# A sum over many-hot rows: the batch in 16 groups of 128 rows, slabs of 40 chunks

### Which function is being tuned?

```python
def _multihot_emb(idx_int, W):            # idx 0/1, int32
    x = idx_int.astype(jnp.float32)
    emb = jnp.einsum('bv,ev->be', x, W)   # e = 64
    return emb / jnp.sum(x, axis=1, keepdims=True)
rate_emb = emb_rate[rate_idx]
genre_emb = _multihot_emb(genre_idx, W_genre)           # 2048 x 25
director_emb = _multihot_emb(director_idx, W_director)  # 2048 x 2186
actors_emb = _multihot_emb(actors_idx, W_actor)         # 2048 x 8030
feats = jnp.concatenate((rate_emb, genre_emb, director_emb, actors_emb), axis=1)
return jnp.einsum('bf,ef->be', feats, W_lin) + b_lin
```

### What does the change do?

The batch is cut into 16 groups of 128 rows. A slab holds 40 chunks by 128 batch columns, comes in one transfer (its rows are 20 KB in HBM), and there are two slabs per group and 32 in all; the ring has 8 buffers. The slab before the last comes in two halves, the last in five parts. Director and genre sums share a PSUM bank, the actor sums have one of their own, each twice. Scaling and adding are one fused instruction on 64 columns. The output stays in SBUF until two stores write it, 15 groups and then one. The matmuls of the rates come after slab 0 (before: after four slabs).

```diff
-NQ = 4
-COLS = BATCH // NQ
+NB = 16
...
-SLAB = 8
+SLAB = 40
...
-RING = SLABS
-WORDS = SLAB * COLS // 2
-LAST_PARTS = [(0, 4), (4, 6), (6, 7), (7, 8)]
+RING = 8
+WORDS = SLAB * P // 2
+LAST_PARTS = [(0, 12), (12, 24), (24, 32), (32, 36), (36, 40)]
...
-            for q in range(NQ):
-                sp.wait_ge(merged, 3 * q + 3)
-                sp.dma_start(rows(q), out_sb[:, q % 2, :, :]).then_inc(out_done[q], 16)
+            rows = out.rearrange("(p b) e -> p b e", b=NB)
+            for i, (lo, hi) in enumerate(((0, NB - 1), (NB - 1, NB))):
+                sp.wait_ge(dg_merged, 2 * hi)
+                sp.wait_ge(act_merged, hi)
+                sp.dma_start(rows[:, lo:hi], out_sb[:, lo:hi, :]).then_inc(out_done[i], 16)
...
             def load(n):
-                for h in range(2):
-                    nc.gpsimd.dma_start(ring[:, n % RING, h * HALF * COLS:(h + 1) * HALF * COLS], x_stream[n, h]
-                                        ).then_inc(landed[n % RING][h], 16)
+                nc.gpsimd.dma_start(ring[:, n % RING, :], x_stream[n]).then_inc(landed[n % RING], 16)
...
+            act.wait_ge(last_landed[0], 16)
+            look(0, part_bits(0))
+            act.wait_ge(folded, 4)
+            look(1, seen[:, 0:FOLD].bitcast(U16))
+            act.wait_ge(last_landed[3], 16)
+            look(2, part_bits(3))
+            act.wait_ge(parts_step, 5)
+            look(3, seen[:, FOLD:2 * FOLD].bitcast(U16))
...
-                nc.vector.tensor_tensor(term[:, :, :], sums[:, :, :], inv[:, :, :].broadcast_to([P, TILES, E]),
-                                        ALU.mult).then_inc(scaled, 1)
...
-                nc.vector.tensor_tensor(out_sb[:, q % 2, :, :], so_far, term[:, :, :], ALU.add).then_inc(merged, 1)
+                nc.vector.scalar_tensor_tensor(out_sb[:, q, :], sums_act[:, 0, :], inv_act[:, :], out_sb[:, q, :],
+                                               ALU.mult, ALU.add).then_inc(act_merged, 1)
...
+            for q in range(NB - 1):
+                check(2 * q)
+                if q >= 1:
+                    add_act(q - 1)
+                add_dirgen(q)
+                check(2 * q + 1)
...
+            dve.wait_ge(last_landed[4], 16)
+            dve.wait_ge(parts_step, 4)
+            nc.vector.tensor_tensor(gathered, gathered, words(4, 0), ALU.bitwise_or).then_inc(parts_step, 1)
+            add_act(NB - 1)
...
-                    if q == 0 and s == 3:
+                    if n == 0:
                         pe.wait_ge(onehot_ready, 1)
                         pe.wait_ge(table_ready, 1)
...
-    x = columns(x).reshape(SLABS, 2, HALF, P, NQ, COLS).transpose(4, 0, 1, 3, 2, 5)
-    stream = np.ascontiguousarray(x).reshape(TOTAL, 2, P, HALF * COLS)
+    x = columns(x).reshape(SLABS, SLAB, P, NB, P).transpose(3, 0, 2, 1, 4)
+    stream = np.ascontiguousarray(x).reshape(TOTAL, P, SLAB * P)
```

More of the change, by code:

```diff
@@ L18 @@
 BATCH = 2048
-NQ = 4
-COLS = BATCH // NQ
-TILES = COLS // P
+NB = 16
+PER_P = BATCH // P
+assert NB == PER_P
 DIR_CHUNKS = DIRECTORS // P
@@ L28 @@
 CHUNKS = DIR_CHUNKS + 1 + ACT_CHUNKS
-SLAB = 8
+SLAB = 40
 HALF = SLAB // 2
 SLABS = CHUNKS // SLAB
-TOTAL = NQ * SLABS
+TOTAL = NB * SLABS
 SHARED = DIR_CHUNKS
-assert CHUNKS % SLAB == 0 and ACT_TAIL <= GENRE_AT and GENRE_AT + GENRES <= P and DIR_CHUNKS == 2 * SLAB + 1
+assert CHUNKS % SLAB == 0 and ACT_TAIL <= GENRE_AT and GENRE_AT + GENRES <= P and SHARED < HALF
 W_DIRTAIL, W_STREAM, W_GENRE = 0, 1, CHUNKS + 1
@@ L54 @@
 ONE_BITS = 0x3F80
-DIR, GEN, ACTR = 0, 1, 2
 REGION = 256
@@ L86, in rec_head @@
         emb_t = small_sb[0:E, at + 2 * E:at + 2 * E + RATES]
[L87 to L91, removed]
+        inv_dg, inv_act = sb("inv_dg", [P, 2, 1], F32), sb("inv_act", [P, 1], F32)
+        sums_dg, sums_act = sb("sums_dg", [P, 2, E], F32), sb("sums_act", [P, 1, E], F32)
+        rate_terms = sb("rate_terms", [P, NB, E], F32)
+        out_sb = sb("out_sb", [P, NB, E], F32)
         seen = sb("seen", [P, WORDS], U32)
-        junk = sb("junk", [P, 4 * COLS], BF16)
+        junk = sb("junk", [P, 12 * P], BF16)
         worst = sb("worst", [P, 4], F32)
@@ L104, in rec_head, with slots @@
         wide_fixed = ring_words[:, 2, 0:2 * (E + 1)].bitcast(F32).rearrange("p (s e) -> p s e", e=E + 1)
-        wide_tail_raw = ring_words[0:DIR_TAIL, 3, 0:COLS]
+        wide_tail_raw = ring_words[0:DIR_TAIL, 3, 0:P]
         wide_tail = wide_tail_raw.bitcast(F32)
[L108 to L113, removed]
+        spare = [bank(f"products{i}", [P, GROUP, E]) for i in range(2)]
+        rates_ps = bank("rates", [P, NB, E])
+        dg = [bank(f"dirgen{i}", [P, 2, REGION]) for i in range(2)]
+        acts = [bank(f"acts{i}", [P, 2, REGION]) for i in range(2)]
+        def slots(region):
+            return region[:, :, :].rearrange("p t (a e) -> p (t a) e", e=E)
+        product_banks = [spare[0], spare[1], rates_ps[:, 0:GROUP, :], rates_ps[:, GROUP:2 * GROUP, :],
+                         slots(acts[1]), slots(dg[1]), slots(acts[0]), slots(dg[0])]
+        landed = [sem(f"x_landed_{r}") for r in range(RING)]
+        next_landed = [sem(f"x_next_to_last_landed_{h}") for h in range(2)]
         last_landed = [sem(f"x_last_landed_{i}") for i in range(len(LAST_PARTS))]
@@ L123, in rec_head @@
         rate_mm, rate_ready = sem("rate_mm"), sem("rate_terms_ready")
-        group_mm = sem("group_mm")
-        inverted, summed, scaled, merged = sem("inverted"), sem("summed"), sem("scaled"), sem("merged")
-        out_done = [sem(f"out_done_{q}") for q in range(NQ)]
+        dg_mm, act_mm = sem("dirgen_mm"), sem("act_mm")
+        dg_inverted, dg_summed, dg_merged = sem("dirgen_inverted"), sem("dirgen_summed"), sem("dirgen_merged")
+        act_inverted, act_summed, act_merged = sem("act_inverted"), sem("act_summed"), sem("act_merged")
+        out_done = [sem(f"out_done_{i}") for i in range(2)]
         excess, verdict_mm, verdict = sem("excess"), sem("verdict_mm"), sem("verdict")
@@ L156, in _ @@
             sp.wait_ge(verdict, 1)
             is_wide = sp.value_load(wide[0:1, 0:1], min_val=0, max_val=1)
-            for q in range(NQ):
-                sp.wait_ge(out_done[q], 16)
-            halves = x_stream.rearrange("n h p c -> (n h) p c")
+            for i in range(2):
+                sp.wait_ge(out_done[i], 16)
             with sp.If(is_wide == 1):
-                with sp.Fori(0, NQ) as q:
+                with sp.Fori(0, NB) as q:
                     sp.wait_ge(wide_merged, past(3 * q))
[L164 to L169, removed]
+                    sp.dma_start(wide_tail_raw, x_dirtail[:, bass.ds(q * P, P)]).then_inc(wide_tail_landed, 16)
+                    with sp.Fori(0, SLABS) as s:
+                        slab = sp.snap(q * SLABS + s)
+                        with sp.Fori(0, SLAB) as j:
+                            sp.wait_ge(wide_used, slab * SLAB + j + 1)
+                            sp.dma_start(wide_raw, x_stream[bass.ds(slab, 1), :, bass.ds(j * P, P)].rearrange("s p n -> (s p) n")
@@ L170, in _ @@
                                          ).then_inc(wide_landed, 16)
                     sp.wait_ge(wide_merged, past(3 * q + 3))
-                    sp.dma_start(rows(q), out_sb[:, 0, :, :]).then_inc(wide_stored, 16)
+                    sp.dma_start(rows[:, bass.ds(q, 1)], out_sb[:, 0:1, :]).then_inc(wide_stored, 16)
                     sp.wait_ge(wide_stored, 16 * q + 16)
@@ L189, in wait_free @@
                 q, s = divmod(n - RING, SLABS)
[L190 to L193, removed]
+                pool.wait_ge(act_mm if s == SLABS - 1 else used, q + 1)
                 pool.wait_ge(checked, n - RING + 1)
-            for n in range(RING, TOTAL - 1):
+            for n in range(RING, TOTAL - 2):
                 wait_free(n)
                 load(n)
+            wait_free(TOTAL - 2)
+            for h in range(2):
+                nc.gpsimd.dma_start(ring[:, RING - 2, h * HALF * P:(h + 1) * HALF * P],
+                                    x_stream[TOTAL - 2, :, h * HALF * P:(h + 1) * HALF * P]).then_inc(next_landed[h], 16)
             wait_free(TOTAL - 1)
             for i, (lo, hi) in enumerate(LAST_PARTS):
-                h, at = lo // HALF, lo % HALF
-                nc.gpsimd.dma_start(ring[:, RING - 1, lo * COLS:hi * COLS], x_stream[TOTAL - 1, h, :, at * COLS:(at + hi - lo) * COLS]
+                nc.gpsimd.dma_start(ring[:, RING - 1, lo * P:hi * P], x_stream[TOTAL - 1, :, lo * P:hi * P]
                                     ).then_inc(last_landed[i], 16)
@@ L219, in _, with look, part_bits @@
             act.wait_ge(rate_mm, 1)
-            nc.scalar.copy(rate_terms[:, :, :], acts[1][:, :, :].rearrange("p t (a e) -> p (t a) e", e=E)).then_inc(rate_ready, 1)
-            def look(part):
+            nc.scalar.copy(rate_terms[:, :, :], rates_ps[:, :, :]).then_inc(rate_ready, 1)
+            def look(i, bits):
+                if i:
+                    act.wait_ge(excess, i)
```

(151 more changed lines are left out.)

64 lines of the change are left out of this document (21 added, 43 removed).

### Where does the old version spend its time?

How to read it: one execution, slowest core, us unless ns; L and a number is a source line. 1 busy time by engine, 2 the same in 40 slices (tenths; PEclk the granted TensorE clock), 3 DMA queues, 4 the chain that set the end, 5 groups by cost and what they waited for, 6 DMA issues and landing times.

```text
span 215.7 us, 3313 instructions
## 1 busy us (share of the span) xinstructions
PE 142.5 (66%) x1436; PEld 125.8 (58%) x1436; DVE 139.3 (65%) x130; ACT 18.8 (9%) x32; POOL 44.4 (21%) x88
## 2 busy tenths in 40 slices
PE   0749799999775656665566665566665665566662
PEld 0649799999664545554455554455554455455561
DVE  6408999999998448855545547745553844674484
ACT  2317710100000000000000000000000000000035
POOL 7930000242343111111112222111113000000000
PEclk9967999679999999999999999999999999999997
DMA  6999999999999999999999999999999999999970
GB/s 188 369 255 214 213 213 217 210 216 213 214 212 215 217 219 213 214 211 215 212 215 213 216 218 214 212 215 214 211 217 210 216 220 213 213 216 210 218 144 24
DMA packets 12874, 45.72 MB, mean 212 GB/s; under 512 B 1452, under 2 KB 2220, under 8 KB 12726
## 3 DMA queue, kind: packets, MB, share of 16 engines
q0 software_dynamic: 11840, 41.99, 97.2%
q1 hardware_dynamic: 1020, 3.53, 4.5%
HBM read 86.97 MB, written 0.52 MB: 406 GB/s over the span
## 4 chain that ended last, share of the span: by engine, by line
DMA 68%; DVE 22%; issue 3%; PE 2%; ACT 2%; POOL 0%; SPq 0%; DVEq 0%; ACTq 0%; POOLq 0%
DMA ring<-x_stream 63%; DVE seen L318 13%; DMA w<-w_pairs 6%; DVE w_rest L266 2%; DVE w_parts L257 2%; ACT junk L226 2%; PE acts L400 2%; DVE onehot L279 1%; PE gens L400 1%; DVE sums L294 1%; DVE rate_i L281 1%; DVE seen L288 1%; ACT junk L237 1%; DVE rate_i L277 1%; DVE onehot L274 1%
## 5 line engine op out<-in xcount | busy, mean ns | idle before, releaser
L318 DVE TENSOR_TENSOR seen<-seen,ring 128x2048 uint32<-128x2048 uint32 x39 | 89.4, 2292 | 60.1 <-DMA ring<-x_stream 59.1
L379 PE MATMUL acts<-w_parts,ring 128*128 128x193 bf16 x1008 | 96.0, 251 | 44.6 <-DMA ring<-x_stream 44.6
L379 PEld LDWEIGHTS acts<-w_parts,ring 128*128 128x128 bf16 x1008 | 83.9, 99 | 56.0 <-DMA ring<-x_stream 55.5
L180 POOL DMA_DIRECT2D ring<-x_stream x78 | 41.5, 552 | 116.5 <-DVE seen L318 112.6
L379 PE MATMUL dirs<-w_parts,ring 128*128 128x193 bf16 x272 | 25.5, 247 | 13.5 <-DMA ring<-x_stream 13.5
L379 PEld LDWEIGHTS dirs<-w_parts,ring 128*128 128x128 bf16 x272 | 21.9, 97 | 17.1 <-DMA ring<-x_stream 16.9
L226 ACT ACTIVATE junk<-ring,minus_one 128x512 bf16<-128x512 uint16 (+1 forms) x3 | 3.4, 1149 | 166.4 <-DMA ring<-x_stream 166.3
L400 PE MATMUL acts<-small_sb,w 128*128 128x128 f32 x50 | 9.1, 358 | 4.5 <-DMA w<-w_pairs 4.5
L400 PEld LDWEIGHTS acts<-small_sb,w 128*128 128x128 f32 x50 | 8.5, 267 | 4.9 <-DMA w<-w_pairs 4.6
L266 DVE TENSOR_TENSOR w_rest<-acts,w_parts 128x512 f32<-128x512 f32 (+1 forms) x7 | 4.4, 635 | 8.7 <-ACT w_parts L214 8.4
L257 DVE TENSOR_TENSOR w_parts<-w_rest,w_parts 128x512 bf16<-128x512 f32 (+1 forms) x11 | 7.0, 646 | 0.0
(11 more groups left out here) (49 smaller groups left out, 48.7 us busy)
## 6 DMA issues: line engine op xcount, KB each, us to landing
ring<-x_stream POOLq DMA_DIRECT2D x79, 512.0 KB, 44.2
w<-w_pairs SPq DMA_DIRECT2D x1, 2048.0 KB, 12.1
w<-w_pairs SPq DMA_DIRECT2D x1, 576.0 KB, 4.1
out<-out_sb SPq DMA_DIRECT2D x4, 128.0 KB, 7.0
small_sb<-small SPq DMA_DIRECT2D x1, 259.0 KB, 4.2
ring<-x_stream POOLq DMA_DIRECT2D x1, 256.0 KB, 46.0
ring<-x_stream POOLq DMA_DIRECT2D x2, 128.0 KB, 46.2
rate_i<-rate SPq DMA_DIRECT2D x1, 48.0 KB
```

The costliest lines, as they stand in the source:

```text
L180: nc.gpsimd.dma_start(ring[:, n % RING, h * HALF * COLS:(h + 1) * HALF * COLS], x_stream[n, h]).then_inc(landed[n % RING][h], 16)
L318: nc.vector.tensor_tensor(seen[:, :], seen[:, :], ring[:, n % RING, :].bitcast(U32), ALU.bitwise_or).then_inc(checked, 1)
L379: return nc.tensor.matmul(region[:, t, 0:MOVING], entries, w_parts[0:rows, slot, 0:MOVING], start=start and t % 2 == 0, stop=stop, skip_gr ...
```

### How fast was the old version?

| what | before |
|---|---|
| median of 3 runs | 217.06 us (217.01 to 217.6) |
| the profiled execution, its own time | 217.34 us |
| its span | 215.7 us |
| TensorE busy with matmuls | 142.5 us, 66% |
| VectorE busy | 139.3 us, 65% |
| ScalarE busy | 18.8 us, 9% |
| mean granted TensorE clock | 0.963 |
| packets of the queue that loads x | 11840, 41.99 MB |
| HBM read | 86.97 MB |

### What was predicted before the run?

The prediction took the stream of x, with DMA engines full, to bound the kernel. From 217.06 it took 0.8 for fewer packets and 0.9 at the end, added 0.2 for the large store: 215.5 us, between 213.4 and 217.2.

### What happened to the run time?

Change in run time: -1.5%.

| what | before | after |
|---|---|---|
| median | 217.09 us (217.01 to 217.6) | 213.86 us (213.65 to 214.03) |
| span of the profiled execution | 215.7 us | 212.2 us |
| last piece of x landed (TensorE's last wait ends) | 210.75 | 208.77 |
| end of the verdict | 213.79 | 210.45 |
| packets of the queue that loads x | 11840 | 5360 |

The ratio is 0.9847, with a 95% interval of 0.9835 to 0.9859: 3.2 us less. The forecast was 215.5 us with a range of 213.4 to 217.2. The direction was right and the time lies in the range, but the gain is twice the 1.6 us forecast. The two profiled executions took 217.34 and 214.03 us; their spans differ by 3.5 us where the medians differ by 3.2.

A forecast was written before the change was run, and what follows sets the result against it.

The forecast's parts named there:

- The load of x bounds the kernel, and cheaper sums inside it save nothing: Whole stream: DMA engines full in nearly every slice, TensorE and VectorE idle beside it; half-slab waits make 197 of 216 us.
- Fewer packets save 0.8 us, 2.2 at most: Stream of x: 16 more packets cost 0.09 us, about 376 per engine go; 2.2 us at most, 0.8 taken.
- After the last landing 2.1 us are left in place of 3.04: Kernel's end: a small OR, a look at 512 values, a smaller sum and the verdict take 2.1 us, saving 0.9.
- The large store costs 0.2 us in the stream: Stream of x: the one large store puts some 100 KB more into it, plus 0.2 us.
- The strongest way to slower: Kernel's start: 20 KB rows delay the weights, first buffers come free after the ring runs dry; 4 us gap, 219.5; slower 0.13.

### Why the gain was twice the forecast

The change cuts the batch into 16 groups, loads x in slabs of 1280 KB with rows of 20 KB, and makes the last sums and looks smaller. It took the kernel from 217.09 to 213.86 us.

**The main cause, 2.0 of the 3.5 us of the span, is that x comes in fewer and larger packets and fewer transfers.** The kernel is bound by its load of x, and the last piece of x landed at 208.77 in place of 210.75 us. A packet is one row of a transfer; each of the 16 DMA engines moves 8 of the 128 rows. With the rows of 30 of the changed kernel's 32 slabs cut into four pieces, and nothing else changed, it took 216.35 us and 6.16 us per slab in place of 6.08: about 3.5 ns for each packet of a DMA engine. With each of these slabs also cut into four transfers it took 217.82: 16 ns for each transfer, or 12 to 21 by the intervals of the two ratios. The change takes the packets of an engine from 656 (79 x 8 + 24) to 296 (37 x 8), 360 less, and the transfers from 82 to 37. 360 x 3.5 ns + 45 x 16 ns = 1.3 + 0.7 = 2.0 us, which is what the trace shows. The prices also give the difference between the two kernels' steady streams, from which they were not taken: for 1280 KB the kernel before needs 12 packets and 1.5 transfers more, 0.066 us, and took 6.145 us for 6.077. Both streams also have some longer gaps between landings after 130 us, whose cause no run shows; they come to about 1 us in each kernel and cancel. The kernel before, with whole slabs as its only change, took 215.53 us as a median of ten runs, four of which took 216.6 to 217.0; in the profiled one, of 215.67 us, the last whole slab landed 1.75 us earlier, where the prices give 39 x (8 x 3.5 + 16) ns = 1.7 us.

**The other 1.5 us lie behind the last landing**, where ScalarE's last look, VectorE's last sum and the last store all became smaller. These were told apart only in part: no run shortened them all in the kernel before.

Point by point, for the forecast:

- *The load of x bounds the kernel, and cheaper sums inside it save nothing.* This held. The busy time of VectorE even grew (139.3 to 146.3 us) and that of TensorE too (142.5 to 152.6 us, with the same 1436 matmuls at a lower clock), while the kernel became faster, and the prices of packets and transfers account for the whole shift of the last landing.
- *Fewer packets save 0.8 us, 2.2 at most.* **This is the step that failed: the term of the stream was too small, 0.8 us where 2.0 were measured.** The prediction read a price off one place: a last half-slab that came in 24 packets per engine in place of 8 took 0.09 us longer. By the prices found, its 16 packets and two transfers more are 0.056 + 0.032 = 0.088 us, so the reading was good. What failed is the step after it, which took 0.8 us of a bound of 2.2 with no row that speaks for a discount. Two slips in the bound itself are small beside this: the change removes 360 packets per engine and not 376, and 376 x 0.09 / 16 is 2.1. That the bound also came near is partly luck, as it put the transfers' share down to packets (0.09 / 16 = 5.6 ns each, where 3.5 was measured).
- *After the last landing 2.1 us are left in place of 3.04.* The mechanism held, and the saving was larger than forecast: 1.7 us are left, 1.4 saved in place of 0.9. On ScalarE no backlog was left, the last look began 0.46 us after the landing; on VectorE the last sum took 0.8 us (209.32 to 210.12) where it had been 2.0. With only the last sum of the kernel before cut to a quarter, the store left 1.11 us earlier and the kernel gained 0.25 us, as ScalarE's last look held the verdict: two paths ended nearly together there, and a large gain needed both shorter.
- *The large store costs 0.2 us in the stream.* A store does hold the load of x up, but the large one did so no more than the three stores of 128 KB that it replaces. In the kernel before, the second such store was issued at 119.66 us, and the two half-slabs that landed next after 122.75 took 5.34 us together where 4.92 is usual; the other two inner stores cost 0.43 and 0.46 us in the same way, 1.3 us in all.

```profile
122.75 0.51 PE L379 MATMUL dirs<-w_parts,ring 128*128 128x193 bf16 x4 [0.94 <-DMA ring<-x_stream]
...
125.56 1.51 PE L379 MATMUL acts<-w_parts,ring 128*128 128x193 bf16 x16 [0.96 <-DMA ring<-x_stream]
128.09 1.51 PE L379 MATMUL acts<-w_parts,ring 128*128 128x193 bf16 x16 [1.02 <-DMA ring<-x_stream]
```

  In the changed kernel the last slab took 7.49 us, from 201.28 to 208.77, with the store of 480 KB beside it. With four stores of 128 KB in the changed kernel no store fell there, and the last slab took 6.25 us, from 202.50 to 208.75. So the large store cost 1.2 us. The two lines, of the changed kernel and of the one with four stores:

```profile
201.28 3.04 PE L421 MATMUL acts<-w_parts,ring 128*128 128x193 bf16 x32 [0.47 <-DMA ring<-x_stream]
```

```profile
202.50 3.05 PE L421 MATMUL acts<-w_parts,ring 128*128 128x193 bf16 x32 [0.47 <-DMA ring<-x_stream]
```

  The kernel with four stores took 0.8 us longer, 214.62. The last and exposed store was larger, 2.44 us from its issue to the end of the span in place of 2.0, and in the trace it went out 0.26 us later, which may have another cause. The forecast left this path out: in the kernel before, the same stretch took 2.36 us.
- *The strongest way to slower: larger packets of x delay the weights, and the ring runs dry.* The first half came true: the weights landed after 15.8 us in place of 12.1, and with x in pieces of 5 KB after 10.8. The first buffer was loaded again at 44.70 in place of 40.48 us, and with the pieces of 5 KB at 38.99. But the ring did not run dry, as this answer on 40 to 60 us of the changed kernel shows (columns: stretch, busy us and count of PE, PEld, DVE, ACT and POOL, clock, DMA share, GB/s):

```profile
40.00:60.00 20.00, 19.85 (x157) 18.97 (x158) 15.26 (x18) 1.01 (x1) 1.59 (x3) 0.73 1.03 217
```

The price of a packet has the size that a rule gives in the Trainium skill, "DMA: Bandwidth & Descriptors", section "Why small descriptors are slow (HBM only)": a fixed overhead of about three cycles per packet inside the DMA engine. With the fabric's 850 MHz from the page's section "Where 436 GB/s comes from", an estimate from that page is 3.5 ns. This case's runs show 3.4 to 3.7 ns; they show the size of the price and not what it is made of. By that rule the overhead is the same for a packet of any size, and here it was still to be had with rows of 8 KB.

The weights' transfer grew from 10.8 to 12.1 to 15.8 us as the rows of x grew from 5 to 8 to 20 KB; with rows of 16 KB, in the kernel before with whole slabs, it took 14.3. The Trainium skill, "DMA: Bandwidth & Descriptors", section "Queues, rings and completion order", says that an engine takes turns between its queues by whole packets, each of which typically holds some 9 to 17 descriptors. The growth fits turns whose size goes with the rows; how many rows a turn holds, no run here shows.

### What carries over to other kernels?

When a kernel is a stream that fills the DMA engines, count packets per engine and transfers: here each cost about 3.5 ns and 16 ns, so cutting both to less than half was worth 1% even from rows of 8 KB. Here a small difference in the rows, multiplied by how often it occurs, came close to the measured size; if such a difference fits the mechanism, put the doubt into the range and not into the centre. At the end, list every path behind the last landing; shortening one of two that end together gives only the slack between them.

### What did the runs show of the hardware?

TensorE's granted clock fell when slabs became larger, though the number of its matmuls, 1436, stayed the same. The changed kernel and the kernel before, 100 to 140 us (columns as above):

```profile
100.00:140.00 40.00, 26.23 (x258) 23.85 (x257) 22.54 (x28) 0.00 (x0) 3.69 (x7) 0.91 1.02 216
```

```profile
100.00:140.00 40.00, 24.94 (x264) 21.16 (x264) 23.70 (x20) 0.00 (x0) 8.47 (x16) 1.00 1.06 215
```

With half-slabs, TensorE idled some 0.95 us before each 16 matmuls and kept its full level, 2.4 GHz. With slabs it idles up to 2.5 us before a group, and then a run of 40 matmuls takes 3.58 us in some slabs and 5.1 in others. Of the slow run below, the granted clock was 0.50 from 109.10 to 112.00 us, which is the lower level, 1.2 GHz; over the fast one, from 121.20 to 124.70, it was 1.00:

```profile
109.11 5.13 PE L421 MATMUL acts<-w_parts,ring 128*128 128x193 bf16 x40 [2.47 <-DMA ring<-x_stream]
...
121.20 3.58 PE L421 MATMUL acts<-w_parts,ring 128*128 128x193 bf16 x40 [2.40 <-DMA ring<-x_stream]
```

The kernel before with whole slabs shows it as well, with a mean of 0.894 in place of 0.963. No cost of it shows here, since in the steady stream a slab's matmuls end before the next slab lands either way.
